# Expert products in two scaled float16 parts, with the weight work cut in halves

## What was changed

Both parts of every operand become float16. So that float16 can hold them, tokens are raised by 2^10, and w1, the hidden values and w2 by powers of two found on the chip for each expert. VectorE takes the largest absolute value of each half of the weights, SyncE sends the per-partition sizes to memory and reads them back on all partitions, and VectorE works out the powers in eleven small operations. For experts 0 and 1 this is done near the end of the attention phase; for the others it lies in the second and third chunks of the expert ahead.

The low part of the hidden values and of the tokens, and the output addition, become operations that multiply by a scalar as well. The weight split, and the search for sizes, are cut in halves, one behind each output addition: sizes in the second chunk, scales in the third, low parts in the fourth. The tables of the next expert's tokens are named in the second chunk, formerly in the third. The loops over turns are written out on all engines.

```diff
-        w1h = sb("w1h", [P, 2, DC, HID], F32R)
...
-        hl = sb("hl", [P, HC, SEG], F32R)
+        w1h = sb("w1h", [P, 2, DC, HID], F16)
...
+        hl = sb("hl", [P, HC, SEG], F16)
...
-                            ev.done(act.activation(hh[:, m, :], hb[:, m % NH, :], ACT.Relu, bias=b1now[:, u, m:m + 1]), "hh")
+                        ev.done(act.activation(hh[:, m, :], hb[:, m % NH, :], ACT.Relu, bias=soon.b1act[:, u, m:m + 1],
+                                               scale=soon.shrink[:, u:u + 1]), "hh")
...
-                            ev.done(dve.tensor_tensor(hl[:, m, :], h[:, m % 2], hh[:, m, :].bitcast(F32),
-                                                      ALU.subtract), "hl")
+                        ev.done(dve.scalar_tensor_tensor(out=hl[:, m, :], in0=h[:, m % 2], scalar=soon.shrink[:, u:u + 1],
+                                                         in1=hh[:, m, :], op0=ALU.mult, op1=ALU.subtract), "hl")
...
-                        if c == NCH - 2:
-                            name_tokens(i, 1)
-                            split_weights(i, 1)
-                        if c == TURN - 2 and more:
-                            name_tokens(i + 1, 0)
-                            split_weights(i + 1, 0)
+                    if c == 1 and e + 1 < E:
+                        name_tokens(e + 1)
                     for t in range(TT):
...
+                        between(e + 1, c, t)
...
+                def between(e, c, t):
+                    if e == E:
+                        return
+                    if e >= 2 and c == 1:
+                        if t == 0:
+                            pev.wait(dve, f"w{e % 2}", e // 2, 2)
+                        soon.part_size(dve, e, e % 2, t // 2, t % 2)
+                        if t == TT - 1:
+                            soon.sizes(dve, e, e % 2)
+                    if e >= 2 and c == 2 and t == 1:
+                        soon.find_scales(dve, e, e % 2)
+                    if c == 3:
+                        low_part(e, t // 2, t % 2)
...
+                def low_part(e, j, f):
+                    u = e % 2
+                    high, low, w = ((w1h, w1l, w1), (w2h, w2l, w2))[j]
+                    xev.wait(dve, "wh", e, 2 * j + f + 1)
+                    scale = soon.up[:, u, 2 * j:2 * j + 1].bitcast(F32)
+                    xev.done(dve.scalar_tensor_tensor(out=soon.half_of(low, u, f), in0=soon.half_of(w, u, f), scalar=scale,
+                                                      in1=soon.half_of(high, u, f), op0=ALU.mult, op1=ALU.subtract), "wl")
...
+    def part_size(self, dve, e, u, j, f):
+        w = (self.w1, self.w2)[j]
+        self.sev.done(dve.tensor_reduce(self.part_stat[:, u, j, f:f + 1], self.half_of(w, u, f), AX, ALU.max,
+                                        apply_absolute_value=True), "part")
...
+                dve.wait_ge(soon.consts, 48)
+                for u in range(2):
+                    dve.wait_ge(soon.pev.sem[f"w{u}"], 32)
+                    for j in range(2):
+                        for f in range(2):
+                            soon.part_size(dve, u, u, j, f)
+                    soon.sizes(dve, u, u)
+                for u in range(2):
+                    soon.find_scales(dve, u, u)
                 stream_item(NGROUPS - 1, NGROUPS - 1, LEAD, tail, len(tail))
```

More of the change, by code:

```diff
@@ L63 @@
 LIFT = 2.0 ** 15
+TOKEN_LIFT = 2.0 ** 10
+HC = HID // P
 RSQRT_MAGIC = 0x5F3759DF
@@ L1215, in sb @@
             return ctx.enter_context(nc.sbuf_tensor("e_" + name, shape, dt))
-        HC = HID // P
         self.ident = sb("ident", [P, P])
@@ L1225, in __init__ @@
         self.xg = sb("xg", [P, 2, TT, D])
+        self.part_stat = sb("part_stat", [P, 2, 2, 2])
+        self.stat = sb("stat", [P, 2, 3])
+        self.spread = sb("spread", [P, 2, P * 3])
+        self.widest = sb("widest", [P, 2, 3])
+        self.power = sb("power", [P, 2, 3], I32)
+        self.up = sb("up", [P, 2, 3], I32)
+        self.fall = sb("fall", [P, 2, 3], I32)
+        self.down = sb("down", [P, 2, 3], I32)
+        self.b1sum = sb("b1sum", [P, 2, HC])
+        self.b1act = sb("b1act", [P, 2, HC])
+        self.shrink = sb("shrink", [P, 2])
+        self.restore = sb("restore", [P, 2])
+        self.sev = Events(nc, ctx, "es", dict(part=4, stat=2, sent=1, spread=1, scale=11), {"sent", "spread"},
+                          {"part", "stat", "sent", "spread", "scale"})
         self.pev = Events(nc, ctx, "ew", dict(w0=2, w1=2, t0=1, t1=1, g0=TT, g1=TT, out0=TT, out1=TT),
                           {"w0", "w1", "t0", "t1", "g0", "g1", "out0", "out1"}, {"g0", "g1", "out0", "out1"})
-        self.xev = Events(nc, ctx, "ex", dict(now=2, wh=2, wl=2, named=1), set())
+        self.xev = Events(nc, ctx, "ex", dict(now=1, wh=4, wl=4, named=1), set())
         self.consts = ctx.enter_context(nc.semaphore("e_consts"))
@@ L1248, in load_all, with half_of, sizes @@
         self.load_weights(sp, 0, 1)
+    def half_of(self, w, u, f):
+        return w[:, u].rearrange("p k n -> p (k n)")[:, f * (DC * HID // 2):(f + 1) * (DC * HID // 2)]
+    def part_size(self, dve, e, u, j, f):
+        w = (self.w1, self.w2)[j]
+        self.sev.done(dve.tensor_reduce(self.part_stat[:, u, j, f:f + 1], self.half_of(w, u, f), AX, ALU.max,
+                                        apply_absolute_value=True), "part")
+    def sizes(self, dve, e, u):
+        self.sev.done(dve.tensor_reduce(self.stat[:, u, 1:2], self.b1[:, e:e + 1].rearrange("p o h -> p (o h)"), AX, ALU.max,
+                                        apply_absolute_value=True), "stat")
+        self.sev.wait(dve, "part", e, 4)
+        self.sev.done(dve.tensor_reduce(self.stat[:, u, 0:3:2], self.part_stat[:, u], AX, ALU.max), "stat")
@@ new lines, in spread_sizes, with find_scales, then @@
+    def spread_sizes(self, sp, e, u):
+        self.sev.wait(sp, "stat", e, 2)
+        self.sev.done(sp.dma_start(self.dram["sizes"][u].rearrange("(p k) -> p k", k=3), self.stat[:, u]), "sent")
+        self.sev.wait(sp, "sent", e, 1)
+        self.sev.done(sp.dma_start(self.spread[:, u], self.dram["sizes"][u].partition_broadcast(P)), "spread")
+    def find_scales(self, dve, e, u):
+        done = [0]
+        def then(ins):
+            done[0] += 1
+            self.sev.done(ins, "scale")
+            self.sev.wait(dve, "scale", e, done[0])
+        widest, power, fall = self.widest[:, u], self.power[:, u], self.fall[:, u]
+        up, down = self.up[:, u].bitcast(F32), self.down[:, u].bitcast(F32)
+        b1 = self.b1[:, bass.ds(e, 1)].rearrange("p o h -> p (o h)")
+        self.sev.wait(dve, "spread", e, 1)
+        then(dve.tensor_reduce(widest, self.spread[:, u].rearrange("p (q k) -> p k q", k=3), AX, ALU.max))
+        then(dve.scalar_tensor_tensor(out=self.widest[:, u, 1:2], in0=self.widest[:, u, 0:1], scalar=float(D), in1=self.widest[:, u, 1:2],
+                                      op0=ALU.mult, op1=ALU.add))
+        then(dve.tensor_scalar(power, widest.bitcast(I32), 23, None, ALU.arith_shift_right))
+        then(dve.tensor_scalar(fall, power, 64.0, -14.0, ALU.max, ALU.add))
+        then(dve.tensor_scalar(power, fall, -1.0, 254.0, ALU.mult, ALU.add))
+        then(dve.tensor_scalar(self.down[:, u], fall, float(1 << 23), None, ALU.mult))
+        then(dve.tensor_scalar(self.up[:, u], power, float(1 << 23), None, ALU.mult))
+        then(dve.tensor_scalar(self.b1sum[:, u], b1, up[:, 0:1], TOKEN_LIFT, ALU.mult, ALU.mult))
+        then(dve.tensor_scalar(self.b1act[:, u], b1, up[:, 1:2], None, ALU.mult))
+        then(dve.tensor_scalar(self.shrink[:, u:u + 1], down[:, 0:1], up[:, 1:2], 1.0 / TOKEN_LIFT, ALU.mult, ALU.mult))
+        then(dve.tensor_scalar(self.restore[:, u:u + 1], down[:, 1:2], down[:, 2:3], None, ALU.mult))
@@ L1540, in _ @@
                     group(g, g % NBUF)
+                for u in range(2):
+                    soon.spread_sizes(sp, u, u)
                 output(NGROUPS - 1, 3)
@@ L1837, in experts_phase @@
         table, token, xg = soon.table, soon.token, soon.xg
-        w1h = sb("w1h", [P, 2, DC, HID], F32R)
[L1839 to L1843, removed]
+        w1h = sb("w1h", [P, 2, DC, HID], F16)
+        w2h = sb("w2h", [P, 2, HC, D], F16)
+        w1l = sb("w1l", [P, 2, DC, HID], F16)
+        w2l = sb("w2l", [P, 2, HC, D], F16)
+        xh = sb("xh", [P, DC, SEG], F16)
+        xl = sb("xl", [P, DC, SEG], F16)
         h = sb("h", [P, 2, SEG])
-        hh = sb("hh", [P, HC, SEG], F32R)
-        hl = sb("hl", [P, HC, SEG], F32R)
+        hh = sb("hh", [P, HC, SEG], F16)
+        hl = sb("hl", [P, HC, SEG], F16)
         og = sb("og", [P, 2, TT, D])
         b2now = sb("b2now", [P, 2, D])
-        b1now = sb("b1now", [P, 2, HC])
         tb = ps("tb", [P, DC, SEG])
@@ L1852, in experts_phase @@
         ob = ps("ob", [P, 2, SEG])
-        TURN = 2 * NCH
-        NTURN = E // 2
         counts = dict(tr=1, xh=DC, xl=DC, h=HC, hh=HC, hraw=HC, hl=HC, o=TT, oc=TT)
@@ L1861, in experts_phase @@
```

(173 more changed lines are left out.)

## The computation

```python
h = relu(einsum('ecd,edh->ech', disp, w1) + b1[:, None, :])
out = einsum('ech,ehd->ecd', h, w2) + b2[:, None, :]
```

## The kernel as it stood

| what | value |
|---|---|
| time, median of 3 (lowest to highest) | 3190.57 us (3189.42 to 3197.15) |
| profiled execution: time, span | 3192.86 us, 3191.1 us |
| TensorE, VectorE, ScalarE, GpSimd busy over the span | 90%, 80%, 59%, 21% |
| 2500 to 2600 us: TensorE, VectorE, ScalarE busy | 97.82, 62.78, 31.49 us |
| 2400 to 2500 us: TensorE, VectorE, ScalarE busy | 96.16, 62.52, 31.23 us |
| granted clock in those two stretches | 0.98, 1.00 |
| second product, L1987: idle before, put down to output additions (L2094) | 15.2 us |
| first product, L1955: idle before | 6.9 us |
| output addition L2094, 128x256 | 424 ns |

### Its profile

How to read it: one execution, slowest core, us unless ns; L and a number is a source line. 1 busy time by engine, 2 the same in 40 slices (tenths; PEclk the granted TensorE clock), 3 DMA queues, 4 the chain that set the end, 5 groups by cost and what they waited for, 6 DMA issues and landing times. The chain is left out here.

```text
span 3191.1 us, 66526 instructions
## 1 busy us (share of the span) xinstructions
PE 2885.2 (90%) x26519; PEld 1729.6 (54%) x26520; DVE 2551.3 (80%) x3560; ACT 1893.5 (59%) x3430; POOL 675.7 (21%) x1035
## 2 busy tenths in 40 slices
PE   5888888872899999999999999999899999999987
PEld 3555555551334343343343333433488888888975
DVE  5888888877899999999999999999256665666567
ACT  2555555540588888888888888888723332332234
POOL 1333333341232322000000000000132243332300
PEclk9999999985799999999999999999899999999999
DMA  2223333335222112222221122202121222212349
GB/s 80 68 84 89 90 93 93 89 91 103 51 55 53 24 37 55 55 55 53 55 51 21 42 55 55 53 22 89 50 74 34 67 80 74 72 41 72 101 149 313
DMA packets 252584, 230.21 MB, mean 72 GB/s; under 512 B 60909, under 2 KB 234989, under 8 KB 252013
## 3 DMA queue, kind: packets, MB, share of 16 engines
q1 hardware_dynamic: 235896, 192.32, 22.9%
q0 software_dynamic: 16384, 33.64, 3.3%
HBM read 124.21 MB, written 101.06 MB: 71 GB/s over the span
## 5 line engine op out<-in xcount | busy, mean ns | idle before, releaser
L1749 ACT ACTIVATE at_ex<-at_so 128x512 f32<-128x512 f32 (+1 forms) x2304 | 1182.5, 575 | 333.9 <-PE at_so L1582 159.9
L1787 DVE TENSOR_REDUCE at_best<-at_p 128x2 f32<-128x1024 f32 (+3 forms) x1280 | 1280.6, 1058 | 95.9 <-PE at_p L1602 70.6
L1621 PE MATMUL at_so<-at_qs,at_ks 50*128 50x512 f16 (+3 forms) x2560 | 722.0, 352 | 11.1 <-ACT at_ex L1749 6.1
L1602 PE MATMUL at_p<-at_ks,at_qs 48*128 48x512 f16 (+3 forms) x2560 | 673.4, 358 | 56.6 <-DVE at_best L1787 54.1
L1692 PE MATMUL at_so<-at_ex,at_vs 128*32 128x256 f32 (+2 forms) x8704 | 699.0, 393 | 0.0
L2023 ACT ACTIVATE e_hh<-e_hb,e_b1now 128x512 fp32r<-128x512 f32 x256 | 176.6, 690 | 518.8 <-PE e_hb L1957 504.5
L1621 PEld LDWEIGHTS at_so<-at_qs,at_ks 50*128 50x128 f16 x2560 | 185.0, 93 | 469.9 <-ACT at_ex L1749 409.7
L1257 POOL DMA_INDIRECT e_xg<-s_xn,e_token x128 | 143.4, 1121 | 1345.3 <-DVE e_token L1252 1223.0
L1987 PE MATMUL e_ob<-e_w2h,e_hh 128*128 128x256 f32 x1024 | 295.2, 288 | 15.2 <-DVE e_og L2094 15.2
L1692 PEld LDWEIGHTS at_so<-at_ex,at_vs 128*32 128x32 f32 x8704 | 171.7, 108 | 228.8 <-issue 113.8
L1988 PE MATMUL e_ob<-e_w2l,e_hh 128*128 128x256 f32 x1024 | 291.8, 285 | 0.0
(11 more groups left out here) (267 smaller groups left out, 4492.8 us busy)
## 6 DMA issues: line engine op xcount, KB each, us to landing
s_v<-a_v SPq DMA_DIRECT2D x64, 256.0 KB, 3.1
s_qk<-a_part SPq DMA_DIRECT2D x128, 128.0 KB, 2.4
at_vs<-s_v SPq DMA_DIRECT2D x32, 512.0 KB
s_eo<-at_empty SPq DMA_DIRECT2D x16, 1024.0 KB
e_w<-w SPq DMA_DIRECT2D x16, 1024.0 KB, 7.6
f_rows<-s_eo SPq DMA_DIRECT2D x32, 512.0 KB, 8.1
at_qs<-s_qk SPq DMA_DIRECT2D x96, 128.0 KB
at_ks<-s_qk SPq DMA_DIRECT2D x96, 128.0 KB
```

Source lines behind the costliest of these rows:

```text
L1602: last = pe.matmul(out, qs[rows, buf, p, qt * P:(qt + 1) * P], ks[rows, buf, p, ch * SEG:ch * SEG + w], start=True, stop=ch != qc)
L1621: last = pe.matmul(so[:, v % NST, at:at + w], ks[rows, r, p, kt * P:(kt + 1) * P], qs[rows, r, p, q0:q0 + w], start=True, stop=not diag)
L1749: ev.done(act.activation(ex[:, v % NE, 0:width], so[:, v % NST, 0:width], ACT.Exp, scale=exp_scale), "ex")
L1787: last = dve.tensor_reduce(best[:, row:row + PAIRS * TT + 1:PAIRS * TT, ch], p1[:, at % NP1, :, to:to + w], AX, ALU.max)
```

## Forecast, written ahead of the run

The prediction took TensorE to set the pace in the experts stage, busy 96 to 98%. From 3190.6 us it took 51 for cadence and 13 for waits, gave back 13: about 3140 us, 8 in 10 between 3120 and 3160.

## On the chip

Faster: a run takes 1.8% less time than it did.

The kernel after takes 3136.7 us, median of four runs (3133.51 to 3141.34), beside 3191.93 us before: a ratio of 0.9824, 95% interval 0.9812 to 0.9836, or 55 us less. The profiled executions have spans of 3136.8 and 3191.1 us.

What follows compares the result with a forecast made beforehand.

Steps and rivals of the forecast that it cites:

- the cadence of TensorE: Experts stage, both products: float16 loses 0.011 us per matmul, a chunk is 1.6 us shorter, 51 us over 32 chunks.
- The waits taken away: TensorE's 15.2 us behind unsplit weight work and 6.9 us ahead of the first product: halves and written-out loop remove 13.
- The new wait: TensorE waiting for the last hidden low part from VectorE: 0.4 us of new waiting per chunk, 13 us given back.
- Naming the tables earlier, and the search for sizes: Tables named a chunk earlier cost nothing, as they arrive early; size reductions and scales lie in idle time of VectorE.

## Looking back

### Why the prediction was right, and which terms were mis-sized

The prediction was 3140 us (3120 to 3160); 3136.7 us was measured. Its mechanism holds, and two of its terms were too small, with opposite signs: 12 us too little taken away and 3 us too little given back. That the total came out 3 us from the measured time is in part luck: in the profiled executions the experts phase gained 58.5 us where the sum said 51, and 4.2 us were lost outside it.

**The main cause is the cadence of TensorE, as forecast.** In the experts phase it was busy 96 to 98% of each 100 us before the change. With float16 parts in place of fp32r ones, matmuls of 512 columns follow after 0.216 us in place of 0.227, and those of 256 columns after 0.109 in place of 0.120. A chunk without waits takes 21.75 us in place of 23.30, 50 us over 32 chunks; the prediction said 51, from the bf16 matmuls of the first layer. With the type put into the kernel before, and nothing else, the time fell by 39 us to 3153.4 us; with the type taken out of the kernel after, it rose by 31 us to 3167.9 us, so all else in the change is worth 24.5 us with fp32r parts. The Trainium skill's page TensorE: Matmul & The Clock Gate, in its section Back-to-back issue gap, gives columns / 2.4 + 2.5 ns for an isolated matmul's gap at the full clock, from which one estimates 109 and 216 ns. The float16 traces, streams of matmuls with a weight load each, agree with that and not with the about 131 ns that the section gives for 512 columns in such a stream; the fp32r ones are about 11 ns above the estimate at either width.

**The waits taken away were mis-sized.** The prediction took away 13 of 22 us that the profile showed as idle ahead of the two products; 3.7 of the 22 us are a wait at the start of the phase, which stays (3.1 us after). Before, the chunks that split weights or close a turn of the loop took 24.9 us more than quiet ones; after, nothing of that is left. The sum is seven waits of 2.42 us on average (16.9 us, of which the profile counts 15.2 as idle), two loop returns (3.5 us), and 4.5 us that no idle column shows: behind three of the seven waits the granted clock was 0.50 for about 3.4 us, and matmuls of 256 columns followed after 0.21 us in place of 0.12. With the weights' low parts put back in one block ahead of the output additions, in the otherwise changed kernel, seven waits of 3.3 us and the lower clock came back, and the time was 3170.2 us, 33 us more. No run put the loop back alone: the two waits at its returns are in both kernels that have it and in none of the four with the turns written out.

**The new wait was rightly placed and a little too small.** The prediction gave back 0.4 us per chunk, since TensorE asks earlier for the last hidden low part while VectorE's block grows; its own figures (0.7 us earlier, a chain 0.4 us longer, 0.6 us to spare) give 0.5. It is 0.49 us, 16 us in all: the low part that multiplies by a per-partition scalar takes 752 ns, the plain subtraction 692, and a block comes every 1.45 us in place of 1.39. With the plain subtraction put back (the bias left out of the low part) the wait fell to 0.03 us and the time to 3117.6 us.

**Naming the tables earlier, and the search for sizes, cost TensorE nothing**, as forecast. In the chunks with the reductions and the eleven small operations, TensorE's only wait is the 0.35 to 0.42 us for the low part that every chunk has.

The account in the experts phase, from the first token transposition to the start of the last output addition: 778.0 us before, 719.5 us after, 58.5 us less; -50 - 25 + 16 = -59. Outside it the profiled execution after is 4.2 us longer: the phase begins 1.7 us later and the rest takes 123.5 us against 121.0. The same code in the run with fp32r parts put back began at 2290.5 us and ended in 121.3 us, so this is the spread between executions, not the change.

Why the next matmul follows an fp32r one about 11 ns later stays open. The addition is the same for 256 and 512 columns; fp32r weight loads take about 190 ns and float16 ones 98, and no run here separates the load from the rest.

### What to carry to other kernels

When one engine sets the pace, price a change by its quiet cadence first, then ask what each helper must now deliver earlier: the float16 parts alone gained 39 us where the cadence was worth 50, because VectorE's weight work, which TensorE already waited for, did not get faster (two operations of about 2.28 us in either type), and the clock fell behind six of those waits in place of three. Break long side work into pieces behind the operations that free a buffer, and look at the granted clock behind each remaining wait, as part of a wait's price can lie in busy time. When an operation on a tight chain gets a scale factor, price the operand form as well as the arithmetic.

### What the runs showed of the hardware that was not expected

- The granted clock fell to 0.50, the lower of TensorE's two levels, 1.2 against 2.4 GHz, within 1.3 us of the end of TensorE waits of two to three microseconds inside otherwise full work: behind 3 of 7 waits of 2.2 us, 6 of 7 of 2.9 us, 6 of 7 of 3.3 us. It fell behind none of the 0.35 to 0.42 us waits of after. The Trainium skill's page TensorE: Matmul & The Clock Gate, section What's actually happening, names the same two levels.
- A scalar per partition cost VectorE time here where a constant did not: the hidden low part went from 692 to 752 ns and the output addition from 425 to 483 ns (medians) with one, while the tokens' low part, with a constant factor, stayed at 681 to 682 ns. ScalarE's high part went from 690 to 778 ns with a scale per partition; with float16 alone it took 687 ns.
- The float16 parts by themselves did not make VectorE faster: the plain low part took 692 ns in fp32r and in float16.
